# An attention and mixture-of-experts layer on one core: x normalised by ScalarE into PSUM, GpSimd's gradient sum moved to the next tile, an expert's rows on 80 partitions

**Trace summary.** The page is one execution under the profiler, slowest core; times in us unless marked ns, Lnnn a source line. Parts: engine busy times, 40 slices in busy tenths (PEclk is TensorE's granted clock), DMA queues, the critical chain, the costliest instruction groups (busy, mean ns, idle before and its releaser), DMA issues. The chain is left out here.

```text
span 2133.8 us, 36575 instructions
## 1 busy us (share of the span) xinstructions
PE 1957.9 (92%) x12372; PEld 1717.8 (81%) x12372; DVE 1209.3 (57%) x2773; ACT 862.9 (40%) x1681; POOL 973.2 (46%) x695
## 2 busy tenths in 40 slices
PE   4899999999999996999999996579999999999996
PEld 2788888888888885677777775469999999999996
DVE  6788888888888886677778777311111111111111
ACT  3556555555655653544655554211111111111111
POOL 3665665666566561055555675622222222222222
PEclk7899999999999998999999997789999999999998
DMA  5101000000100103121011110157777777777774
GB/s 205 32 31 43 30 30 30 27 32 29 40 30 29 42 10 122 45 69 34 8 40 40 40 30 11 40 184 237 239 246 251 235 234 240 249 248 231 233 246 125
DMA packets 105152, 230.31 MB, mean 108 GB/s; under 512 B 21684, under 2 KB 85771, under 8 KB 96400
## 3 DMA queue, kind: packets, MB, share of 16 engines
q1 hardware_dynamic: 80528, 217.42, 29.3%
q0 software_dynamic: 24576, 12.29, 3.8%
HBM read 194.08 MB, written 67.62 MB: 123 GB/s over the span
## 5 line engine op out<-in xcount | busy, mean ns | idle before, releaser
L1707 DVE TENSOR_TENSOR c_gT<-bank,c_sil 128x480 f32<-128x480 f32 x128 | 84.2, 658 | 614.2 <-PE bank L1624 601.4
L1724 POOL DMA_INDIRECT out_rows<-c_ya,c_xa x64 | 99.4, 1553 | 525.6 <-DVE c_yb L1697 516.5
L1149 POOL DMA_INDIRECT slots<-b_row,b_index x256 | 281.3, 1099 | 98.0 <-issue 71.5
L1624 PE MATMUL bank<-c_gT,c_w 128*128 128x160 f32 x1536 | 225.7, 303 | 0.0
L1624 PE MATMUL bank<-c_xT,early 128*128 128x160 f32 x1536 | 215.6, 300 | 0.5 <-ACT c_xT L1676 0.5
L1624 PE MATMUL bank<-c_xT,c_w 128*128 128x160 f32 x1536 | 213.9, 299 | 0.0
L1624 PEld LDWEIGHTS bank<-c_xT,early 128*128 128x128 f32 x1536 | 211.9, 191 | 0.6 <-ACT c_xT L1676 0.6
L1624 PEld LDWEIGHTS bank<-c_gT,c_w 128*128 128x128 f32 x1536 | 210.3, 190 | 2.6
L1624 PEld LDWEIGHTS bank<-c_xT,c_w 128*128 128x128 f32 x1536 | 210.4, 190 | 0.0
L1683 ACT ACTIVATE c_sil<-bank 128x480 f32<-128x480 f32 x128 | 73.0, 570 | 247.8 <-PE bank L1624 247.8
L391 POOL TENSOR_TENSOR a_prob<-a_prob,a_prec 128x1024 f32<-128x1024 f32 x33 | 62.7, 1900 | 128.7 <-DVE a_prec L685 128.7
(11 more groups left out here) (317 smaller groups left out, 5327.6 us busy)
## 6 DMA issues: line engine op xcount, KB each, us to landing
early<-in_e1T SPq DMA_DIRECT2D x32, 1536.0 KB, 7.2
c_w<-in_e1T SPq DMA_DIRECT2D x32, 1536.0 KB, 6.7
c_w<-in_e2T SPq DMA_DIRECT2D x64, 768.0 KB, 8.8
slots<-a_fill SPq DMA_DIRECT2D x16, 516.0 KB, 3.7
c_xa<-slots SPq DMA_DIRECT2D x64, 129.0 KB
a_x_in<-in_x SPq DMA_DIRECT2D x32, 128.0 KB, 2.0
xT_tiles<-a_xT SPq DMA_DIRECT2D x32, 128.0 KB, 1.7
swaT_tiles<-a_swaT SPq DMA_DIRECT2D x32, 128.0 KB, 1.7
```

The costliest lines, as they stand in the source:

```text
L1149: pool.indirect_dma_start(out=T["slots"], out_offset=bass.IndirectOffsetOnAxis(ap=index[:, t, k:k + 1], axis=0), in_=row[:, t % 2, k, :], ...
L1624: return nc.tensor.matmul(out, lhsT, rhs, start=first, stop=last, skip_group_check=True)
L1707: dve.tensor_tensor(flat(gT[p][:, g * H:(g + 1) * H, :]), psum[2 + 2 * g][:, 0:H * CAP], flat(sil[:, g * H:(g + 1) * H, :]), ALU.mult).the ...
L1724: pool.indirect_dma_start(out=T["out"], out_offset=bass.IndirectOffsetOnAxis(ap=x[:, D + 1:D + 2].bitcast(U32), axis=0), in_=y[:], in_offs ...
```

**Old kernel.**

| what the profile shows | before |
| --- | --- |
| median of three runs | 2139.36 us |
| the profiled execution: its time, its span | 2135.53 us, 2133.8 us |
| TensorE, VectorE, ScalarE, GpSimd busy in the span | 92%, 57%, 40%, 46% |
| stage 1, from 150 to 600 us: TensorE, VectorE, GpSimd busy | 428.17, 381.95, 278.43 us of 450 |
| last stage, from 1400 to 2100 us: TensorE busy, DMA share | 697.75 us of 700, 0.74 |
| granted TensorE clock in both stretches | 1.00 of full speed |
| GpSimd's multiply of prob (line 391), 33 times: idle just before | 128.7 us |
| GpSimd's gradient sum (line 383), 33 times: mean of one | 2886 ns |

**Task.**

```
mod = silu(c) @ wmod -> sa, ca, ga, sb, cb, gb
h = layernorm(x) * (1 + ca) + sa                   # x: 4096 x 256
x_in = concat(mem, h)                              # 64 memory rows ahead
swa = attention(x_in)                              # 4 heads, causal, window 128
# one step of gradient descent on an MLP (256 -> 1024 -> 256, silu)
# that is to map x_in to swa: forward, backward, new w1, b1, w2, b2
mem_out = MLP_new(x_in)
x = x + ga * (sigmoid(swa @ lin1.T) * swa + sigmoid(mem_out @ lin2.T) * mem_out)
h = layernorm(x) * (1 + cb) + sb
# 64 experts, top 8 of each token, capacity 160 rows an expert
out_e = (x1 * silu(x2)) @ w2_e.T,  x1, x2 = split(rows_e @ w1_e.T)    # FFN 768
x = x + gb * (shared_expert(h) + sum of weight * out_e over a token's experts)
```

**Modification.** Stage 1: the offset -mean * rstd is computed once for all tiles. ScalarE normalises x of the next tile, after its sigmoids, into the upper half of PSUM bank 6. VectorE multiplies it there by mod 1, and adds mod 0 on the way to SBUF. GpSimd's gradient sum of tile n-1, which came after gp in tile n, comes in tile n+1 after xm_low, ahead of prob. Last stage: the 160 rows of an expert are two halves of 80 partitions in one tile and one load, where they were a tile of 128 and one of 32; the transposes, the weighting and the scatter go by these halves.

```diff
--- before.py
+++ after.py
@@ -39,6 +39,7 @@
 FC = FFN // P
 CAP = 160
 CAP_B = CAP - P
+HALF = CAP // 2
 ROW = D + 2
 NEG = -1e30
 EPS = 1e-5
@@ -176,6 +177,7 @@
         moments = sb("moments", [P, TILES, 2])
         rstd = sb("rstd", [P, TILES])
         half = sb("half", [P, TILES])
+        offset = sb("offset", [P, TILES])
         x_in = [sb(f"x_in{p}", [P, D]) for p in range(2)]
         xm = sb("xm", [P, D])
         xms = [split(f"xm{q}", [P, D]) for q in range(4)]
@@ -279,7 +281,7 @@
 
             def step(n, p):
 
-                sp.wait_ge(S("xm_scaled"), n) if known(n, 1) else sp.wait_ge(S("xm"), 1)
+                sp.wait_ge(S("xn"), n) if known(n, 1) else sp.wait_ge(S("xm"), 1)
                 sp.dma_start(x_in[p][:], x_rows[bass.ds((n + 1) * P, P), :]).then_inc(S(f"x_in{p}"), 16)
                 keep_xT(n)
                 keep_swaT(n - 1)
@@ -387,6 +389,10 @@
                 wait_past(pool, S("dW_mm"), 4 * n - 8)
                 pool.tensor_tensor(xms[q][1][:], xm[:], xms[q][0][:].bitcast(F32), ALU.subtract)\
                     .then_inc(S("xm_low"), 1)
+                if known(n, 2):
+                    if not known(n, 3):
+                        pool.wait_ge(S("d_zero"), 1)
+                    sums(n - 2)
                 pool.wait_ge(S("prec"), n + 1)
                 pool.tensor_tensor(prob[:], prob[:], prec[:].unsqueeze(2).to_broadcast([P, HEADS, 2 * P]),
                                    ALU.mult).then_inc(S("prob"), 1)
@@ -402,8 +408,6 @@
 
                 wait_past(pool, S("dz"), 2 * n)
                 pool.tensor_tensor(gp[:], om[:], sg[:], ALU.add).then_inc(S("gp"), 1)
-                if known(n, 1):
-                    sums(n - 1)
                 pool.wait_ge(S("e"), n + 1)
                 wait_past(pool, S("e_sum"), n)
                 pool.tensor_tensor(e_sum[:], e_sum[:], e[:], ALU.add).then_inc(S("e_sum"), 1)
@@ -419,6 +423,7 @@
 
             weight_low(3, "w2T_low", dW2, w2T)
             tiles(pool, body)
+            sums(LAST - 1)
             sums(LAST)
 
         @block.scalar
@@ -438,6 +443,13 @@
                 act.copy(flat(xT[:]), bank(6, D)).then_inc(S("xT"), 1)
                 wait_past(act, S("z_mm"), 2 * n)
                 act.copy(flat(xTs[0][:]), bank(6, D)).then_inc(S("xT_high"), 1)
+
+            def normalise(n, p, loads):
+
+                act.wait_ge(S(f"x_in{p}"), loads * 16)
+                m = n - 1
+                act.activation(psum[6][:, D:2 * D], x_in[p][:], ACT.Identity, scale=rstd[:, bass.ds(m, 1)],
+                               bias=offset[:, bass.ds(m, 1)]).then_inc(S("xn"), 1)
 
             def error_high(m, pm):
 
@@ -492,6 +504,10 @@
                 wait_past(act, S("gp"), n)
                 act.activation(sg[:], zb[:], ACT.Sigmoid).then_inc(S("sg"), 1)
                 act.activation(om[:], zb[:], ACT.Sigmoid, scale=-1.0).then_inc(S("om"), 1)
+                if n is not LAST:
+                    if not known(n, 1):
+                        act.wait_ge(S("offset"), 1)
+                    normalise(n + 1, 1 - p, pairs + 1)
                 act.wait_ge(S("probT_mm"), 2 * n + 2)
                 wait_past(act, S("o_mm"), n)
                 act.copy(flat(probT[:, 2:4, :, :]), bank(2)).then_inc(S("probT_hi"), 1)
@@ -586,24 +602,22 @@
                 ins.then_inc(S("moments"), 1)
                 dve.wait_ge(S("moments"), 1)
                 inverse_sqrt(dve, S("rstd"), 0, rstd[:], moments[:, :, 1], half[:])
+                dve.scalar_tensor_tensor(out=offset[:], in0=moments[:, :, 0], scalar=-1.0, in1=rstd[:],
+                                         op0=ALU.mult, op1=ALU.mult).then_inc(S("offset"), 1)
 
             dve.wait_ge(S("mod"), 1)
             dve.wait_ge(S("b1row_in"), 32)
             dve.wait_ge(S("masks"), 1)
 
-            def modulate(n, p, loads):
-
-                dve.wait_ge(S(f"x_in{p}"), loads * 16)
-
+            def modulate(n):
+
+                dve.wait_ge(S("xn"), n)
+                xn = psum[6][:, D:2 * D]
+                dve.tensor_tensor(xn, xn, mod[:, 1, :], ALU.mult).then_inc(S("xm_scaled"), 1)
                 dve.wait_ge(S("xT_mm"), n)
                 dve.wait_ge(S("xm_low"), n)
-                m = n - 1
-                dve.scalar_tensor_tensor(out=xm[:], in0=x_in[p][:], scalar=moments[:, bass.ds(m, 1), 0],
-                                         in1=mod[:, 1, :], op0=ALU.subtract, op1=ALU.mult)\
-                    .then_inc(S("xm_scaled"), 1)
                 dve.wait_ge(S("xm_scaled"), n)
-                dve.scalar_tensor_tensor(out=xm[:], in0=xm[:], scalar=rstd[:, bass.ds(m, 1)],
-                                         in1=mod[:, 0, :], op0=ALU.mult, op1=ALU.add).then_inc(S("xm"), 1)
+                dve.tensor_tensor(xm[:], xn, mod[:, 0, :], ALU.add).then_inc(S("xm"), 1)
 
             def turned_low(n):
                 dve.wait_ge(S("xT_high"), n + 1)
@@ -691,7 +705,7 @@
                         dve.wait_ge(S("d_zero"), 1)
                     gather_dW(n - 2, dW1T if p else dW2, (1, 2, 3, 4))
                 if n is not LAST:
-                    modulate(n + 1, 1 - p, pairs + 1)
+                    modulate(n + 1)
                 if not first:
                     grad_z(n - 1)
                 dve.wait_ge(S("probT_mm"), 2 * n + 1)
@@ -1609,14 +1623,12 @@
         mod, ident = buf["mod"], buf["ident"]
         w1 = [buf["early"][:, 0:DC * 2 * FFN].rearrange("p (k f) -> p k f", k=DC), sb("w1_1", [P, DC, 2 * FFN])]
         w2 = [sb(f"w2_{p}", [P, FC, D]) for p in range(2)]
-        xa = [sb(f"xa{q}", [P, ROW]) for q in range(4)]
-        xb = [sb(f"xb{q}", [CAP_B, ROW]) for q in range(4)]
+        x = [sb(f"x{q}", [HALF, 2, ROW]) for q in range(4)]
         xT = [sb(f"xT{p}", [P, DC, CAP]) for p in range(2)]
         sil = sb("sil", [P, FC, CAP])
         gT = [sb(f"gT{p}", [P, FC, CAP]) for p in range(2)]
         yT = sb("yT", [P, DC, CAP])
-        ya = sb("ya", [P, D])
-        yb = sb("yb", [CAP_B, D])
+        y = sb("y", [HALF, 2, D])
         H = FC // 2
         Y_BANK = (5, 7)
 
@@ -1646,8 +1658,8 @@
                 p = q % 2
 
                 wait_past(sp, S("added"), (n - 3) * 32)
-                sp.dma_start(xa[q][:], T["slots"][bass.ds(n * CAP, P), :]).then_inc(S(f"x_in{q}"), 16)
-                sp.dma_start(xb[q][:], T["slots"][bass.ds(n * CAP + P, CAP_B), :]).then_inc(S(f"x_in{q}"), 16)
+                sp.dma_start(x[q][:], T["slots"][bass.ds(n * CAP, CAP), :].rearrange("(h p) d -> p h d", h=2))\
+                  .then_inc(S(f"x_in{q}"), 16)
                 if not isinstance(n, int) or n >= 1:
 
                     wait_past(sp, S("h_mm"), (n - 1) * 4)
@@ -1692,10 +1704,11 @@
 
                 dve.wait_ge(S("yR_mm"), n + 1)
                 wait_past(dve, S("added"), n * 32)
-                dve.scalar_tensor_tensor(out=ya[:], in0=psum[6][:, 0:D], scalar=xa[q][:, D:D + 1], in1=mod[:, 5, :],
-                                         op0=ALU.mult, op1=ALU.mult)
-                dve.scalar_tensor_tensor(out=yb[:], in0=psum[6][0:CAP_B, D:2 * D], scalar=xb[q][:, D:D + 1],
-                                         in1=mod[0:CAP_B, 5, :], op0=ALU.mult, op1=ALU.mult).then_inc(S("y"), 1)
+                for h in range(2):
+                    ins = dve.scalar_tensor_tensor(out=y[:, h, :], in0=psum[6][0:HALF, h * D:(h + 1) * D],
+                                                   scalar=x[q][:, h, D:D + 1], in1=mod[0:HALF, 5, :],
+                                                   op0=ALU.mult, op1=ALU.mult)
+                ins.then_inc(S("y"), 1)
 
             def step(n, q, rows_in, weights_in):
                 p = q % 2
@@ -1720,10 +1733,11 @@
 
                 wait_past(pool, S("added"), n * 32)
                 wait_apart(pool, S("y"), n + 1, S("passed_pool"))
-                for y, x in ((ya, xa[q]), (yb, xb[q])):
+                for h in range(2):
+                    token = x[q][:, h, D + 1:D + 2].bitcast(U32)
                     pool.indirect_dma_start(
-                        out=T["out"], out_offset=bass.IndirectOffsetOnAxis(ap=x[:, D + 1:D + 2].bitcast(U32), axis=0),
-                        in_=y[:], in_offset=None, bounds_check=last_row, oob_is_err=True,
+                        out=T["out"], out_offset=bass.IndirectOffsetOnAxis(ap=token, axis=0),
+                        in_=y[:, h, :], in_offset=None, bounds_check=last_row, oob_is_err=True,
                         compute_op=ALU.add).then_inc(S("added"), 16)
 
             experts(pool, step)
@@ -1732,12 +1746,12 @@
         @block.tensor
         def _(pe):
             def turn_x(n, q, rows_in):
-                pe.wait_ge(S(f"x_in{q}"), rows_in * 32)
+                pe.wait_ge(S(f"x_in{q}"), rows_in * 16)
                 wait_past(pe, S("xT"), n)
                 for k in range(DC):
-                    nc.tensor.transpose(psum[0][:, k * CAP:k * CAP + P], xa[q][:, k * P:(k + 1) * P], ident[:])
```

(12 more changed lines are left out.)

**Forecast.** TensorE was taken as the busy engine in stage 1 and the bound of the last stage. From 2139.4 us, 28 for stage 1's gap and 21 for turning rows came off, giving 2090 us, range 2072 to 2115.

**After the run.** The kernel now needs 3.1% less time.

The kernel now takes 2075.22 us (median of four runs, 2070.79 to 2076.69) against 2139.61 us; the ratio is 0.9692, with a 95% interval of 0.9672 to 0.9711. It is 64 us faster. 2090 us was forecast, and the range of 2072 to 2115 holds the measured time.

The account below looks back on a forecast made before the run.

Parts of the forecast that it names:

- TensorE's gap in stage 1: Stage 1: TensorE's 1.0 us wait per tile for VectorE's probT copy closes; 31 us over 31 tiles, counted as 28.
- a later wait that might show: Stage 1: another TensorE wait may appear once the gap closes, so 28 us is counted instead of 31.
- ScalarE's normalise pass: Stage 1: ScalarE has over 4 us of idle time behind its sigmoids for the extra pass.
- GpSimd's moved sum: Stage 1: the gradient sum (2886 ns) fits into the 3.9 us that GpSimd is idle before prob.
- the strongest way to a slower kernel: Moved sum holds VectorE's negate, h is late, each tile loses 1 us, 80 rows break the pace: 2165 us; slower 0.04.
- Turning the rows: Last stage: four 80-row transposes keep the 0.11 us pace; at most 0.39 us less per expert, 0.33 counted, x 64 = 21.
- Scatter and loads lie off the path: Last stage: scatter and loads have the same rows and lie off the path, so no time is counted for them.

**Why the prediction was right, and where it was off.**

The direction, the place and the range were right. The two causes of the 64 us are these, each worth half: VectorE's second modulate pass no longer waits for GpSimd, and TensorE turns an expert's rows without going between 128 and 32 rows, with the rows in one load so that the next weights come in time. With the first stage's change alone the kernel took 2108.05 us, with the last stage's alone 2107.75, with neither 2139.86.

**TensorE's gap in stage 1: right, and a little undersized.** The forecast said that TensorE waits about 1.0 us in each tile for a copy of VectorE's, which is late because its second modulate pass is shut out by a GpSimd multiply, and that this wait would go. It went: TensorE is busy for 450.00 of 450 us, before for 428.17, and stage 1 is 31.0 us shorter. The forecast had computed 31 and then took 3 off for a later wait that might show; none did. The cause was isolated: with only the intermediate of the two passes put in PSUM, and both passes left to VectorE, the kernel took 2104.78 us, where the kernel before took 2138.14 beside it. The second pass went from 2.41 to 0.48 us, while GpSimd's multiply ran beside it. This agrees with the Trainium skill, "SBUF — State Buffer", section "Who interferes with whom": a VectorE instruction with two inputs in SBUF and a GpSimd instruction that reads SBUF exclude each other for the whole instruction, and one with at most one SBUF input, outside VectorE's modes that use both of its ports, does not take part.

**ScalarE's normalise pass: room for it, but no need of it.** The forecast was right that ScalarE had the time. But the kernel in which ScalarE does nothing for modulate (2104.78 us) is as fast as the one with the changed stage 1 alone (2108.05).

**GpSimd's moved sum: the forecast took it for harmless because it fits into idle time; it is harmless only beside the other part.** With modulate as before and the sum moved, the kernel took 2171.65 us, 31.8 us more. The mechanism is the one that the forecast had named as the strongest way to a slower kernel: the sum holds VectorE's negate of four numbers per partition (1.12 us, median 1114 ns in the changed kernel, 171 ns before), and exponentials, sigmoids and GpSimd's multiplies come later. What TensorE waited for was xm (0.58 us in one tile) and the copy of probT behind it (1.28 us), not h as named, as those multiplies hold the old modulate pass. In the changed kernel that pass is free of GpSimd, so the delay ends in slack. The forecast priced this way at 2165 us, with the last stage no faster; a microsecond more in each of 31 tiles would already be 2170. Measured, the steady tiles took 0.93 us more, and in three tiles the granted clock fell to half, which cost about 1.5 us in each. The sum's move brought no gain either: without it the kernel took 2105.73 us, with it 2108.05, within each other's intervals.

**Turning the rows: the step that was mis-sized.** The forecast took the pace of 0.11 us per transpose from the way back, and so a saving of at most 0.39 us per expert, of which it counted 0.33. It measured 0.54: the turn fell from 0.82 to 0.28 us. The way back streams 128 columns of the identity in each transpose, the new turn only 80, and 4 x 80 columns are just what the old one streamed (2 x 128 + 2 x 32). So the old turn's columns were worth 0.28 us, and the other 0.54 us went mostly into changing four times between 128 and 32 rows, some 0.13 us each. A kernel that kept the two tiles, but padded the small one to 128 rows, turned 512 columns in 0.43 us; more columns at one height take half the time of fewer at two. That the 32 columns were narrow, and not only that the rows were few, was not tested apart; going by the 0.07 us between transposes of 80 columns it can be at most 0.08 of the 0.54 us. A further 0.06 us, not in the forecast, is saved in the projection behind the turn, so an expert takes 0.59 us less where nothing waits (10.54 us, before 11.13). The Trainium skill, "TensorEngine Tiling (Array Packing)", section "Key Properties", says that changing the tiling mode drains the TensorE; the trace agrees, with some 0.13 us for each change between 128 and 32 rows, and none between 128 and 80.

**"Scatter and loads lie off the path": wrong, and this was the step that failed.** They lie off it only as long as an expert takes TensorE 11.1 us. SyncE issues, in order, the rows of an expert, its w1 and the w2 of the one before; the rows wait for an earlier scatter to land (420.4 us of waiting in 500 with the new last stage alone), and so do the weights behind them. Once TensorE needs only 10.54 us, w2 is the last to come. The change merges the two loads of rows into one, which issues w2 0.55 us earlier (1.20 us after the rows, against 1.75). With the last stage's change but two loads, the kernel took 2124.67 us: 13.1 us less than before, where one load gives 32.1 less. The padded kernel, which also keeps two loads, took 2126.19. So the quicker turn alone is worth 12 or 13 us here, and the merged load lets the other 19 or so through. Even so 0.10 us per expert is lost to the wait for w2 (10.64 on average, 10.54 where nothing waits): 6 of the 38 us that 0.59 x 64 would be. So the forecast's 21 us came from two errors that pull apart: the turn was taken too small, and the limit behind it, with the merged load that lifts it, was not seen; with two loads 21 would have been too much. What the merged load is worth with the old turn was not tried; in the kernel before TensorE waits for no load from 1450 to 1950 us, so there was no wait there for it to shorten.

**What to carry to other kernels.**

An engine with idle time can still hold another through the port they share, so ask of each VectorE pass on the path whether it reads two operands in SBUF while GpSimd works, and put one of them in PSUM before moving any work to another engine; a tiny instruction is held as long as a big one. Don't let a group of transposes go back and forth between 128 and 32 rows: cut the rows into equal parts or pad them (80 rows next to 128 cost nothing here). When the bounding engine gets quicker by a few per cent, look up how much earlier than needed its next operands land, and what stands ahead of them in the queue that issues them: here one issue of 0.5 us decided over more than half of the last stage's gain.

**What the runs showed of the hardware that was not expected.**

- A VectorE negate of 128 x 4 numbers, in and out of SBUF, took 0.17 us alone and 1.12 us when a GpSimd add had begun 1.30 us before it; it ended with that add. The Trainium skill, in the section on who interferes with whom of "SBUF — State Buffer", counts such a tensor_scalar among the instructions that can contend, and the trace agrees.
- Where both TensorE's waits in a tile grew to 0.58 and 1.28 us, its granted clock was at half of full speed for about 3.4 us behind them in three of 32 tiles, though no wait in that stretch was over 1.4 us, and one such tile took 25.77 us where the next took 23.93. With one wait of 1.0 us a tile, as before, the clock stayed at 1.00 from 150 to 600 us.
- fp32 transposes on TensorE follow each other at 0.11 us for 128 columns and at 0.07 us for 80, though each shows 0.27 and 0.23 us in the profile. A change from 128 to 32 rows or back adds some 0.13 us, one from 64 back to 128 some 0.09, one between 128 and 80 nothing.
